# A state-space mixer and a binarised FFN on 8 cores: the layer norms and FFN tails in batches between the matmul stretches, the second weight scale folded into the weights

## The edit

- Setup: the signs of w2 are multiplied by the row's scale on VectorE before they are stored; the store of the scales to DRAM, their load and their broadcast (`a2rep`) are gone, and with them one of two passes at the read-out of `pcA` and `pcB`. The small parameters have buffers of their own.
- FFN: no layer norm, transpose or input load is emitted among the steps of a half. After each half its two tiles are read out, normalised, added and stored, one tile after the other; then the next input load is emitted, and after the second half the sums for the unit after next.
- Mixer: the layer norms run over all four tiles at once, with all four transposes, before the B matmuls of the next unit; `dterms` comes just before the mixer.
- Buffers: `u1`, `u2` and `n2tm` have 4 buffers each, `sx` 4 for 5; the scans come after all four B matmul groups.

```diff
-        sx = [sb(f"sx{r}", [128, 2 * H], F32) for r in range(5)]
+        sx = [sb(f"sx{r}", [128, 2 * H], F32) for r in range(4)]
...
-        n2tm = [sb(f"n2tm{r}", [128, H], BF16) for r in range(3)]
+        n2tm = [sb(f"n2tm{r}", [128, H], BF16) for r in range(4)]
         junk = [sb(f"junk{r}", [128, H], BF16) for r in range(2)]
-        u1 = [sb(f"u1_{r}", [128, T], F32) for r in range(2)]
-        u2 = [sb(f"u2_{r}", [128, T], F32) for r in range(2)]
+        u1 = [sb(f"u1_{r}", [128, T], F32) for r in range(4)]
+        u2 = [sb(f"u2_{r}", [128, T], F32) for r in range(4)]
...
-            dve(lambda e, chunk=chunk: e.tensor_copy(a2col[:, chunk:chunk + 1], st3[:, 4:5]),
-                reads=["st3.q"], writes=["a2col"])
+            dve(lambda e: e.tensor_scalar(n1tm[:, :], n1tm[:, :], st3[:, 4:5], None, ALU.mult, ALU.bypass),
+                reads=["n1tm", "st3.q"], writes=["n1tm"])
             dma("gp", lambda e, chunk=chunk: e.dma_start(
                 out=s_w2b[chunk * 128:(chunk + 1) * 128, :], in_=n1tm[:, :]),
                 reads=["n1tm"], writes=["s_w2b"], sem="dws")
...
-        for chunk in range(8):
-            dma("gp", lambda e, chunk=chunk: e.dma_start(out=s_a2[chunk, :], in_=a2col[:, chunk]),
-                reads=["a2col"], writes=["s_a2"], sem="dws")
-        dma("sp", lambda e: e.dma_start(out=amo[1][0:1, :], in_=s_a2.rearrange("c p -> (c p)")[None, :]),
-            reads=["s_a2"], writes=["amo1"], sem="dp")
...
-        dve(lambda e: e.tensor_copy(a2rep[:, :], pcm[0][:, :]), reads=[PCM[0][0], PCM[0][1]], writes=["a2rep"])
...
-        slot_of = {key: i % 5 for i, key in enumerate(halfseq)}
+        slot_of = {key: i % 4 for i, key in enumerate(halfseq)}
...
+        def ln_tile_stats(srcap, srcres, jslot):
+            act(lambda e: e.activation(junk[0][:, :], srcap, AF.Square, accum_out=st3[:, 17:18]),
+                reads=[srcres], writes=["junk0", "st3.q2"])
+            dve(lambda e: e.tensor_scalar(junk[1][:, :], srcap, 1.0, None, ALU.mult, ALU.add, accum_out=st3[:, 16:17]),
+                reads=[srcres], writes=["junk1", "st3.s"])
...
+            act(lambda e: e.activation(wt2[:, 0:1], wt2[:, 0:1], AF.Sqrt), reads=["wt2"], writes=["wt2"])
+            dve(lambda e: e.reciprocal(st3[:, 19:20], wt2[:, 0:1]), reads=["wt2"], writes=["st3.rs"])
+            dve(lambda e: e.tensor_tensor(st3[:, 18:19], st3[:, 18:19], st3[:, 19:20], ALU.mult),
+                reads=["st3.nm", "st3.rs"], writes=["st3.nm"])
...
-                if t3u is not None and b == 1:
-                    t3_one(t3u, 0)
-                if t3u is not None and b == 2:
-                    t3_one(t3u, 1)
-                if b >= 1:
-                    scan_tail(b - 1)
-            scan_tail(3)
+                dve(lambda e, b=b, bk=bk, hp=hp: e.tensor_tensor(u1[b][:, :], pb[bk][:, :], g_a[:, hp * T:(hp + 1) * T], ALU.mult),
+                    reads=[PB[bk], "ga"], writes=[f"u1.{b}"])
+                dve(lambda e, b=b, bk=bk, hp=hp: e.tensor_tensor(u2[b][:, :], pb[bk][:, :], g_b[:, hp * T:(hp + 1) * T], ALU.mult),
+                    reads=[PB[bk], "gb"], writes=[f"u2.{b}"])
+            for b in range(4):
+                hp = b % 2
+                dve(lambda e, b=b: e.tensor_tensor_scan(u1[b][:, :], u1[b][:, :], u1[b][:, :], dlc[:, b:b + 1], ALU.add, ALU.bypass),
...
-        def ln3_sums(u, mixt, m):
-            mt, mres = mixt[m]
-            act(lambda e, m=m, mt=mt: e.activation(junk[0][:, :], mt, AF.Square, accum_out=st3[:, 4 + m:5 + m]),
-                reads=[mres], writes=["junk0", "st3b.q"])
-            dve(lambda e, m=m, mt=mt: e.tensor_scalar(junk[1][:, :], mt, 1.0, None, ALU.mult, ALU.add, accum_out=st3[:, m:m + 1]),
-                reads=[mres], writes=["junk1", "st3b.s"])
-
...
+        def ln3_batch(u, mixt):
+            c, s, xres, xtiles = unit_tiles(u)
+            for m in range(4):
+                mt, mres = mixt[m]
+                act(lambda e, m=m, mt=mt: e.activation(junk[0][:, :], mt, AF.Square, accum_out=st3[:, 4 + m:5 + m]),
+                    reads=[mres], writes=["junk0", "st3b.q"])
+                dve(lambda e, m=m, mt=mt: e.tensor_scalar(junk[1][:, :], mt, 1.0, None, ALU.mult, ALU.add, accum_out=st3[:, m:m + 1]),
...
+            for m in range(4):
+                mt, mres = mixt[m]
+                tb = m % 2
+                act(lambda e, m=m, mt=mt, tb=tb: e.activation(tt[tb][:, :], mt, AF.Identity,
+                                                              scale=st3[:, 12 + m:13 + m], bias=st3[:, 8 + m:9 + m]),
+                    reads=[mres, "st3b.rs", "st3b.nm"], writes=[f"tt{tb}"])
+                dve(lambda e, m=m, tb=tb, xt=xtiles[m]: e.tensor_tensor(xt, xt, tt[tb][:, :], ALU.add),
+                    reads=[xres[m], f"tt{tb}"], writes=[xres[m]])
+
+        def ln2_batch(u):
+            c, s, xres, xtiles = unit_tiles(u)
+            for m in range(4):
+                act(lambda e, m=m, xt=xtiles[m]: e.activation(junk[0][:, :], xt, AF.Square, accum_out=st2[:, 4 + m:5 + m]),
+                    reads=[xres[m]], writes=["junk0", "st2.q"])
+                dve(lambda e, m=m, xt=xtiles[m]: e.tensor_scalar(junk[1][:, :], xt, 1.0, None, ALU.mult, ALU.add, accum_out=st2[:, m:m + 1]),
+                    reads=[xres[m]], writes=["junk1", "st2.s"])
...
+            for m in range(4):
+                act(lambda e, m=m, xt=xtiles[m]: e.activation(n2tm[m][:, :], xt, AF.Identity,
+                                                              scale=st2[:, 12 + m:13 + m], bias=st2[:, 8 + m:9 + m]),
+                    reads=[xres[m], "st2.rs", "st2.nm"], writes=[f"n2tm{m}"])
...
         def mixer_back(u, next_u):
-            c, s, xres, xtiles = unit_tiles(u)
             mixt = mixes(u)
             cmm_one(u, 0)
             cmm_one(u, 1)
             mix_one(u, 0, mixt)
-            ln3_sums(u, mixt, 0)
             cmm_one(u, 2)
             mix_one(u, 1, mixt)
-            ln3_sums(u, mixt, 1)
             cmm_one(u, 3)
             mix_one(u, 2, mixt)
-            ln3_sums(u, mixt, 2)
             mix_one(u, 3, mixt)
-            ln3_sums(u, mixt, 3)
+            ln3_batch(u, mixt)
             if next_u is not None:
                 t1(next_u)
-            ln3_math(u)
-            for m in range(2):
-                ln3_apply_x1(u, mixt, m, xres, xtiles)
-                ln2_sums(u, m, xres, xtiles)
-            ln2_math_cols(u, 0, 2)
-            ln2_apply(u, 0, xres, xtiles)
-            ln2_apply(u, 1, xres, xtiles)
-
-        def mixer_tail_a(u):
-            c, s, xres, xtiles = unit_tiles(u)
-            mixt = mixes(u)
-            for m in (2, 3):
-                ln3_apply_x1(u, mixt, m, xres, xtiles)
-                ln2_sums(u, m, xres, xtiles)
-
-        def mixer_tail_b(u):
-            c, s, xres, xtiles = unit_tiles(u)
-            ln2_math_cols(u, 2, 4)
-            ln2_apply(u, 2, xres, xtiles)
-            ln2_apply(u, 3, xres, xtiles)
+            ln2_batch(u)
+            t3_one(u, 0)
+            t3_one(u, 1)
+            t3_one(u, 2)
+            t3_one(u, 3)
 
...
                 ffn1(0)
-                ffn1(1)
-                ffn2(0)
-                for hb in range(2, 32):
+                for hb in range(1, 32):
                     ffn1(hb)
                     ffn2(hb - 1)
-                    if hf == 0:
-                        if hb == 2 and u >= 1:
-                            tail_h1(u - 1)
-                        if hb == 3:
-                            emit_xloads(2 * u + 5)
-                        if hb == 5:
-                            mixer_tail_a(u)
-                        if hb == 8:
-                            mixer_tail_b(u)
-                        if hb == 16:
-                            t3_one(u, 2)
-                            t3_one(u, 3)
-                    if hf == 1:
-                        if hb == 2:
-                            h0_finish(u)
-                        if hb == 16:
-                            emit_xloads(2 * u + 6)
-                            if u + 2 < NU:
-                                fe1a(u + 2)
                     if (hb - 1) % 4 == 3:
-                        emit_w1_load(gbase + (hb - 1) // 4 + 2)
-                        emit_w2_load(gbase + (hb - 1) // 4 + 2)
+                        emit_piece_load(gbase + (hb - 1) // 4 + 2)
                 ffn2(31)
-                emit_w1_load(gbase + 9)
-                emit_w2_load(gbase + 9)
-                if hf == 0:
-                    for mg in range(2):
-                        dve(lambda e, mg=mg: e.tensor_tensor(mo[mg][:, 0:H], pcm[mg][:, :], a2rep[:, :], ALU.mult),
-                            reads=[PCM[mg][0], PCM[mg][1], "a2rep"], writes=[f"mo{mg}"])
-                        dve(lambda e, mg=mg: e.tensor_tensor(mo[mg][:, 0:H], mo[mg][:, 0:H], b2rep[:, :], ALU.add),
-                            reads=[f"mo{mg}", "b2rep"], writes=[f"mo{mg}"])
-
-
...
-        def evac_h1(u):
-            for mg in range(2):
```

(123 more changed lines are left out.)

307 lines of the change are left out of this document (92 added, 215 removed).

## The program it belongs to

```python
def reference(x, steps_raw, G_raw, A_raw, B_mat, C_mat, D_vec, w1, b1, w2, b2):
    # x [16, 4096, 1024]; mixer: P = 256 two-state oscillators, real and imaginary input
    def mixer(x):
        Bu = einsum('blh,pht->blpt', x, B_mat)
        xs = associative_scan(2x2 recurrence over l, driven by Bu)
        Cy = einsum('blpt,hpt->blht', ys, C_mat)
        return Cy[..., 0] - Cy[..., 1] + x * D_vec
    def ffn(x):                                   # w1 [4096, 1024], w2 [1024, 4096]
        h = gelu(einsum('bsd,hd->bsh', x, mean_abs_row(w1) * sign(w1)) + b1)
        return einsum('bsh,dh->bsd', h, mean_abs_row(w2) * sign(w2)) + b2
    x = x + layernorm(mixer(layernorm(x)))
    x = x + layernorm(ffn(layernorm(x)))
    return x
```

## Where the time went without the edit

| | us |
|---|---|
| median of 2 timed runs | 4160.05 (4145.15 to 4174.95) |
| profiled execution, time | 4135.81 |
| its span, slowest core (all cores 4120.3 to 4134.1) | 4134.1 |
| TensorE matmuls busy | 2409.0 (58%) |
| VectorE busy | 1504.3 (36%) |
| ScalarE busy | 1401.1 (34%) |
| mean granted TensorE clock, 8 cores | 0.860 to 0.871 of full speed |

### Profiler output for the unedited kernel

The page is one execution under the profiler, slowest core; times in us unless marked ns, Lnnn a source line. Parts: engine busy times, 40 slices in busy tenths (PEclk is TensorE's granted clock), DMA queues, the critical chain, the costliest instruction groups (busy, mean ns, idle before and its releaser), DMA issues.

```text
span 4134.1 us, 44232 instructions; the slowest of 8 cores (4120.3 to 4134.1 us)
## 1 busy us (share of the span) xinstructions
PE 2409.0 (58%) x14412; PEld 1450.2 (35%) x14412; DVE 1504.3 (36%) x3300; ACT 1401.1 (34%) x2149; POOL 73.5 (2%) x132
## 2 busy tenths in 40 slices
PE   0000003675858576758576767676776767585966
PEld 0000001343525353535343434443443434352534
DVE  1000027526161616162525343343434352616132
ACT  4530001333333433334333333333333333333342
POOL 0000100000000000000000000000000000000000
PEclk9999999897979787979888888888887879797988
DMA  5675302272727363727363645455554637272745
GB/s 194 212 194 132 101 11 92 109 248 98 248 93 248 108 228 117 245 92 254 113 227 130 213 154 193 173 187 180 170 197 142 224 119 248 98 248 81 267 146 189
DMA packets 177779, 695.03 MB, mean 168 GB/s; under 512 B 78825, under 2 KB 78991, under 8 KB 110738
## 3 DMA queue, kind: packets, MB, share of 16 engines
q1 hardware_dynamic: 151314, 591.54, 43.3%
q0 software_dynamic: 17536, 67.12, 4.1%
q10 hardware_dynamic: 8704, 33.56, 2.2%
HBM read 608.27 MB, written 67.11 MB: 163 GB/s over the span
## 4 chain that ended last, share of the span: by engine, by line
PE 37%; DVE 20%; DMA 19%; issue 13%; ACT 9%; DVEq 1%; ACTq 0%; POOLq 0%; SPq 0%; POOL 0%
PE pb L946 17%; PE pcA L963 10%; PE pcB L963 9%; DMA sx<-x 3%; DMA w2s<-scr_w2t 3%; DVE sx L837 2%; ACT tt L834 2%; DVE u L732 2%; DMA scr_a<-a2col 2%; DMA w1s<-scr_w1t 2%; ACT L953 1%; DMA scr_w1b<-n1tm 1%; DMA outb<-w 1%; DMA scr_w2b<-n1tm 1%; ACT gel L953 1%
## 5 line engine op out<-in xcount | busy, mean ns | idle before, releaser
L946 PE MATMUL pb<-n2fm,w1s 128*128 128x256 bf16 x8192 | 1146.8, 287 | 111.3 <-DVE u L758 75.4
L946 PEld LDWEIGHTS pb<-n2fm,w1s 128*128 128x128 bf16 x8192 | 841.1, 103 | 491.1 <-issue 190.7
L953 ACT ACTIVATE gel<-pb,b1col,a1col 128x256 bf16<-128x256 f32 x1024 | 569.0, 563 | 1308.4 <-PE pb L946 1307.6
L963 PE MATMUL pcA<-w2s,gel 128*128 128x512 bf16 x2048 | 668.6, 411 | 553.0 <-ACT gel L953 540.2
L963 PE MATMUL pcB<-w2s,gel 128*128 128x512 bf16 x2048 | 661.6, 407 | 15.4 <-DVE mo L1003 15.4
L963 PEld LDWEIGHTS pcA<-w2s,gel 128*128 128x128 bf16 x2048 | 197.3, 102 | 629.4 <-issue 601.9
L411 PE MATMUL pcA<-amo,outb 1*128 1x512 f32 x2 | 2.0, 1122 | 561.2 <-DMA amo<-scr_a 561.2
L963 PEld LDWEIGHTS pcB<-w2s,gel 128*128 128x128 bf16 x2048 | 212.6, 104 | 304.2 <-issue 98.9
L662 ACT ACTIVATE junk<-sx 128x1024 bf16<-128x1024 f32 x64 | 67.6, 1056 | 503.0 <-DVE cC L571 400.6
L752 PE MATMUL pb<-n1fm,cB 128*128 128x512 bf16 x512 | 176.4, 513 | 89.2 <-DVE u L758 73.0
L664 DVE TENSOR_SCALAR_CACHE_REDUCE junk<-sx 128x1024 bf16<-128x1024 f32 x64 | 78.0, 1218 | 402.9 <-DMA sx<-x 398.7
(11 more groups left out here) (303 smaller groups left out, 2387.7 us busy)
## 6 DMA issues: line engine op xcount, KB each, us to landing
w1s<-scr_w1t SPq DMA_DIRECT2D x256, 1024.0 KB, 6.1
w2s<-scr_w2t SPq DMA_DIRECT2D x256, 1024.0 KB, 6.8
sx<-x ACTq DMA_DIRECT2D x32, 1024.0 KB, 9.7
outb<-w SPq DMA_DIRECT2D x32, 512.0 KB, 4.5
tt<-w SPq DMA_DIRECT2D x32, 512.0 KB, 5.5
out<-outb POOLq DMA_DIRECT2D x32, 512.0 KB, 7.1
out<-amo POOLq DMA_DIRECT2D x32, 512.0 KB, 7.4
scr_w1b<-n1tm POOLq DMA_DIRECT2D x8, 1024.0 KB, 7.2
```

Source lines behind the costliest of these rows:

```text
L946: pe(lambda e, k=k, bk=bk, wr=wr, hbq=hbq, hf=hf: e.matmul(pb[bk][:, 0:256], w1s[wr][:, k * 512 + hbq * 128: k * 512 + hbq * 128 + 128], n ...
L953: act(lambda e, hb=hb, bk=bk, gs=gs: e.activation(gel[gs][:, :], pb[bk][:, 0:256], AF.Gelu, bias=b1col[:, hb:hb + 1], scale=a1col[:, hb:hb ...
L963: pe(lambda e, hb=hb, mg=mg, ng=ng, wr=wr, gs=gs, hbq=hbq: e.matmul(pcm[mg][:, ng * 512:(ng + 1) * 512], gel[gs][:, mg * 128:(mg + 1) * 12 ...
```

## A guess before measuring

No engine was taken as full (TensorE busy 150.51 of a unit's 215 us); waits between units and Gelus queued on ScalarE bound it. 4134 - 125 + 50 + 20 = about 4080 us; predicted 4085, range 3990 to 4240.

## Measured

The edit saved 5.2% of the run time.

| | us |
|---|---|
| before, median of 10 timed runs | 4144.91 |
| after, the runs that the ratio counts (5 timed, and the profiled one) | 3921.91 to 3938.67 |
| ratio after / before | 0.9483, 95% interval 0.9455 to 0.951 |
| profiled execution, time | 3928.96 |
| its span, slowest core | 3927.1 |

The ratio leaves out six of the 11 timed runs of after, in which the cores of one die or both ran longer at a lower clock and with which the median would be 4053.38 us.

The account below looks back on a forecast made before the run.

Parts of the forecast that it names:

- Setup: Before the first unit: scales' round trip goes, tables are built while weights are still transposed; net about -125 us.
- C's loads and transposes: End of setup: only these stay behind VectorE's scan tables, some 25 us.
- scaling the signs: Setup: multiplying w2's signs by their scale adds about 2 us in each of 8 chunks.
- The clean halves: FFN halves without inner gaps: about 57 us each once started; the second ends about 77 us after the first.
- The strongest counter-case: Weights late for gapless halves, plus omitted handoffs: unit 230 us, time 4270 us; slower by over 2%: 0.20.
- the sum for a unit: Each of 16 units: 57 + 77 + 84 = 218 us against 215, so +3 us each, about +50.
- the chain of work between units: Gap between units: finishing, input load, sums, mix, norms and B in series, 84 us against some 54 before.
- the input load: Within the serial work between units: loading the input takes 10 us.
- B and the first Gelu: Last term of the serial work between units: 14 us, stated for B.
- First and last unit: Both ends of the series of units: together +20 us, on top of about +50 for 16 units.

## Review

### Why the prediction was wrong

The kernel was forecast 55 us faster and came out 207 us faster by its spans.

**The main cause of the gain is the folded scale.** Folding the scale of w2 into the stored signs, with the old schedule and everything else kept, brought the ratio to 0.9551, where the whole change has 0.9483. In spans it is 173.4 of 207.0 us: 113 in the setup, and 60 from the read-out passes that go. The second part is by size: three passes of 1.22 us in each of 16 units are 59 us. The new schedule without the fold measured 0.9966. On top of the fold it adds 34 us of span; the two ratios' intervals touch (0.9484 to 0.9618 against 0.9455 to 0.951), but each of the three times counted with the fold alone (at least 3960.83 us) is above each of the six of the whole change (at most 3938.67).

**Setup, forecast -125 us: right.** The first unit's own norms begin 123 us earlier (669.8 to 547.2). Two waits went at once: the 77 us in which the scales' eight tiny stores, their load and their broadcast went round, and the table work on VectorE (581.5 to 645.4 us), which stood behind them only because VectorE takes its instructions in order. The forecast let 25 us remain for C's loads and transposes, and they take 27. It charged 16 us for scaling the signs; the eight multiplications took 1.29 us each, 10.3 us in all, and the weights' transposes end 15 us later than before. How much of that delay is the multiplications' was not followed. From its norms to the first FFN the first unit then takes 107 us instead of 98 (99 with the scale folded alone, so this is the new order's doing), and the FFN starts 114 us earlier (768.1 to 654.2).

**The clean halves, forecast 57 and 77 us: right within 2 us.** In one unit after, the first half takes 57.1 us (1075.4 to 1132.5) and the second 75.0. The strongest counter-case was that weights for gapless halves would come late. They did not: 302 GB/s in the clean stretch, and TensorE's waits for `w2s` are 4.8 us in the whole kernel.

**The step that failed is the sum for a unit, forecast at 218 us, +3 us against before** (57 for the first half, 77 for the second, 84 for the chain of work between units). It takes 209 us (207.6 on average, since the last of the 14 is short), 6 us less than before. Each term was near, but the forecast was a small difference of large sums, times 16. Of the 153 us between the sum of the forecast (4080) and the span (3927), 14 units at 9 us are 127. This is one gap between units after, from TensorE's timeline (in brackets the idle time before the row and what ended it), and as its last row the start of w2 matmuls in the second half:

```profile
999.96 1.89 PE L754 MATMUL pcA<-cC,ys 128*128 128x512 bf16 x7 [1.05 <-DVE mo L918]
1008.43 3.57 PE L754 MATMUL pcB<-cC,ys 128*128 128x512 bf16 x8 [6.58 <-DVE mo L918]
1029.67 3.30 PE L754 MATMUL pcA<-cC,ys 128*128 128x512 bf16 x8 [17.66 <-DVE mo L770]
1050.55 1.86 PE L669 MATMUL pt<-id,n1tm 128*128 128x128 bf16 x16 [14.96 <-DVE n1fm L673]
1062.11 3.27 PE L834 MATMUL pt<-id,n2tm 128*128 128x128 bf16 x24 [9.69 <-ACT n2tm L826]
1071.92 3.61 PE L708 MATMUL pb<-n1fm,cB 128*128 128x512 bf16 x16 [1.73 <-DVE u L714]
1077.08 1.03 PE L884 MATMUL pb<-n2fm,w1s 128*128 128x256 bf16 x8 [0.67 <-DVE u L714]
1078.60 0.59 PE L901 MATMUL pcA<-w2s,gel 128*128 128x512 bf16 x2 [0.49 <-ACT gel L891]
...
1151.53 0.63 PE L901 MATMUL pcA<-w2s,gel 128*128 128x512 bf16 x1 [17.04 <-ACT gel L891]
```

From the last FFN matmul to the first w2 matmul of the next unit it takes 80 us, where the chain of two tiles' finishing, input load, sums, mix, norms and B matmuls was put at 84. By its terms, in the timeline of the next gap (1207.3 to 1288.3, 81 us): finishing two tiles 15.7 us for 16; the input load 6.4 for 10; sums, D terms and statistics 7.5 for 7; the mix with its sums 14.6 for 12; the norms 25.2 for 25; B and the first Gelu 11.7 for 14. The load was sized by a row of before in which it shared the DMA engines with the weight stream (9.7 us). In its new place the stream has stopped (only the 512 KB store of the tile just finished runs beside it), and it lands in 6.0; put back beside the stream it took 10.4. The other error is one of counting: the chain ran to the first w2 matmul, but the 57 us of the first half hold the stretch from the first w1 matmul, 3.2 us earlier, so it was counted twice. (The forecast does not say where its 14 us for B end. If they were meant to end at the first w1 matmul, nothing is counted twice, but B took 8.3 us and that term is 5.7 too long.) Load (3.6) and double count (3.2) make 7 of the 9 us; the second half, 2 us shorter than forecast, is the rest.

**First and last unit, forecast +20 us on top of +3 each, without a working: wrong, -8 in all.** The first unit costs 11 us more. The last one costs 20 us less, 5 of them by the fold alone, since its halves are clean and no next gap is there to pay for it.

**What the new order trades.** After, a unit's FFN is 36 us shorter and its gap 30 us longer. Each of the two pieces put back into the halves by itself cost more than it gave. The norms of two tiles shortened the gap by 8 us and lengthened the FFN by 23; loads and sums shortened it by 9 and lengthened it by 11. The FFN lengthens in two ways: Gelus wait on ScalarE, and behind each wait TensorE runs at half clock, where two matmuls with w2 take 1.01 to 1.06 us instead of 0.59. Part of the new order's gain is in the B matmuls, which the forecast held only inside its chain: with the scans put back between them a unit takes 8.9 us more, more than the 2 us a unit that the new order gives on top of the fold.

The three pieces put back one at a time cost 15.1, 2.3 and 8.9 us a unit, 26 in sum, where all of the old order costs 2.3 (210.0 against 207.6). They depend on each other. Among the steps of the new order the norms of two tiles meet the scans of the next unit on VectorE, and ScalarE waits there 11 us a unit more than in the old order, where the scans begin earlier and the norms come later. That could be up to half of the difference; no run separates it, the rest was not followed, and finishing a half's tiles among the next half's steps was not put back alone.

The Trainium skill, page "PSUM — Partial Sum Buffer", section "Engine vs sequencer instructions", says that the queues of ScalarE, VectorE and GpSimdE are strictly first in, first out. The trace agrees: ScalarE stood 11.08 us with ready Gelus behind an instruction that waited for VectorE, and VectorE stood until 581.5 us before tables that needed nothing from the scales.

The Trainium skill, page "TensorE: Matmul & The Clock Gate", section "What's actually happening", gives TensorE two clocks, 1.2 GHz when idle or cold and 2.4 GHz when busy. This case agrees: the granted clock is 1.00 in the clean stretch of 35 us and 0.67 on average in the gap of 78 us, and a pair of w2 matmuls takes 0.59 us in the one and 1.06 us right behind a stall of 17 us.

### What to carry to other kernels

A factor that is constant along the contraction can go into the stored weights (rounded to their type): it takes a pass off every read-out, and here its own transport through memory held up all of VectorE's setup behind it. Before work is put among the steps of a matmul pipeline, look at what its engine and its partner engine have queued just then: the pipeline pays for the longest of those queues and for a restart at half clock, more than for the work. The price of such a piece holds for one order of the rest: ask what else the new order has put on the same engine. When two schedules are compared by sums, let each term begin where the last one ends, and take a transfer's time from a stretch with the traffic of its new place.

### What the runs showed that had not been expected

- Stores of 512 bytes, 4 bytes from each of 128 partitions, took 7.1 to 10.8 us each, longer than a 1 MB input load on quiet DMA engines (6.0 us). One load of all 4 KB as a single row took 2.26 us.
- The same 1 MB load took 6.0 us in the gap, 9.7 and 10.4 us beside the weight stream; the 512 KB stores of the output took 3.2 us in the gap, 7.1 and 7.4 us beside it.
- Putting the norms of two tiles among the steps cost 23 us of FFN time, though they hold ScalarE for only some 10 us (six passes of 1.06 to 1.24 us, and two table loads of 1.28 us for the square root among the Gelus).
- ScalarE loads its function table anew (1.28 us) when it goes from Gelu to the square root of a norm and back. With the norms in batches outside the halves the kernel has 68 such loads for 130 before, 80 us less of ScalarE's time in all. What this alone is worth was not measured.
